# Load order, finer loads and three more idle-time matmuls ahead of the first group norm

### Which function is being tuned?

```python
x = x + L0(_gn(x), ...)   # x: (8, 32, 128, 128) f32
x = x + L1(_gn(x), ...)   # 3x3 convolutions, 8x8 transform, gate
x = x + L2(_gn(x), ...)   # 3x3 convolutions, Haar edge
x = x + L3(_gn(x), ...)   # two 3x3 convolutions of summed experts

def _gn(v, G=32, eps=1e-05):   # mean and variance of each channel of each image
    return ((g - m) / jnp.sqrt(s + eps)).reshape(v.shape)

def L0(x):
    q = conv2d(conv2d(x, q_w, 0), q_dw, 1, groups=c)           # 1x1, then 3x3 depthwise
    kv = conv2d(conv2d(x, kv_w, 0), kv_dw, 3, groups=2 * c)    # 1x1, then 7x7 depthwise
    k, v = kv[:, :c], kv[:, c:]
    out = ifft2(fft2(patches8x8(q)) * fft2(patches8x8(k))).real
    return conv2d(layernorm_c(out) * v, proj_w, 0) + proj_b
```

### What was edited?

The image's second half is loaded as four single chunks (before: one part of two chunks and two single ones). The constants are issued ahead of the last two chunks (`n1 == CH - 1` is the part of chunk 6) instead of behind the image. The upper halo is issued behind the first part of the q matrices instead of ahead of it. Nine `keep_warm` calls stand ahead of the first group norm instead of six. No other statement changes.

```diff
-RAW_PARTS = (0, CH // 4), (CH // 4, CH // 2), (CH // 2, 3 * CH // 4), (3 * CH // 4, CH - 1), (CH - 1, CH)
+RAW_PARTS = ((0, CH // 4), (CH // 4, CH // 2)) + tuple((n, n + 1) for n in range(CH // 2, CH))
...
             for (n0, n1), land in zip(RAW_PARTS, raw_land):
+                if n1 == CH - 1:
+                    sp.dma_start(const[:, :], const_in).then_inc(const_land, 16)
                 sp.dma_start(xs[:, BANK * n0:BANK * n1], bands_in[:, HALO * W + BANK * n0:HALO * W + BANK * n1]).then_inc(land, 16)
-            sp.dma_start(const[:, :], const_in).then_inc(const_land, 16)
-            sp.dma_start(xs_top, bands_in[:, 0:HALO * W]).then_inc(raw_above, 16)
 
             at = N_BASIS + N_QTOEP // 2
             sp.dma_start(region(0, at), qtoep_in[:, 0:at]).then_inc(qtoep_land, 16)
+            sp.dma_start(xs_top, bands_in[:, 0:HALO * W]).then_inc(raw_above, 16)
...
             pe.wait_ge(tk_zero, 1)
-            keep_warm(GNB, 6)
+            keep_warm(GNB, 9)
             group_norm(0)
             make_tq()
```

### What did one profiled run look like?

One profiled execution on the slowest core, in us unless ns is written; L12 is line 12 of the kernel. 1 busy time (PEld: TensorE's weight loads), 2 busy tenths in 40 slices (PEclk: granted clock), 3 DMA queues, 4 the chain that ended last, 5 costly groups with the idle time before them and its releaser, 6 DMA issues.

```text
span 333.6 us, 8486 instructions; the slowest of 8 cores (332.0 to 333.6 us)
## 1 busy us (share of the span) xinstructions
PE 311.4 (93%) x3638; PEld 199.9 (60%) x3638; DVE 204.1 (61%) x400; ACT 158.1 (47%) x279; POOL 97.4 (29%) x133
## 2 busy tenths in 40 slices
PE   8399999988989999879997999999999999999996
PEld 3299998976878997366675343334533335434443
DVE  2740626057988937878510952995899699840355
ACT  1156169789666877636626003500386500485100
POOL 1250155125411414866300005000450185540000
PEclk9879999999999999989999999999999999999999
DMA  7999000004100000600342000550006400034233
GB/s 171 294 288 247 22 2 2 2 2 179 75 1 4 2 4 2 164 2 3 90 103 48 2 0 2 126 136 0 2 17 147 100 0 2 3 84 113 67 126 128
DMA packets 8391, 23.02 MB, mean 69 GB/s; under 512 B 1406, under 2 KB 2942, under 8 KB 7710
## 3 DMA queue, kind: packets, MB, share of 16 engines
q1 hardware_dynamic: 8306, 22.35, 25.1%
q0 software_dynamic: 48, 0.13, 0.1%
HBM read 11.94 MB, written 2.10 MB: 42 GB/s over the span
## 4 chain that ended last, share of the span: by engine, by line
PE 73%; DVE 9%; ACT 7%; DMA 4%; issue 2%; POOL 2%; SPq 1%; POOLq 0%
PE ps L630 38%; PE ps L509 9%; PE ps L645 6%; PE ps L550 5%; ACT arena L864 4%; DMA arena<-q_toeplitz 3%; DVE arena L1136 2%; PE ps L768 2%; PE ps L517 2%; PE ps L486 2%; PE ps L472 2%; ACT arena L869 1%; PE ps L568 1%; PE ps L619 1%; DVE small L1121 1%
## 5 line engine op out<-in xcount | busy, mean ns | idle before, releaser
L630 PE MATMUL ps<-arena,late 128*32 128x512 f32 (+3 forms) x840 | 84.2, 556 | 0.2
L630 PEld LDWEIGHTS ps<-arena,late 128*32 128x32 f32 x840 | 33.3, 108 | 49.3 <-issue 46.8
L1111 DVE TENSOR_TENSOR arena<-ps,arena 64x256 f32<-64x256 f32 x64 | 27.1, 423 | 28.2 <-ACT arena L864 27.7
L630 PE MATMUL ps<-arena,l3w 128*32 128x512 f32 (+3 forms) x432 | 41.7, 546 | 0.2 <-DVE arena L1089 0.2
L851 ACT ACTIVATE arena<-ps 112x512 f32<-112x512 f32 (+2 forms) x56 | 31.9, 594 | 18.9 <-PE ps L509 9.5
L846 ACT ACTIVATE arena<-xs,small 128x512 f32<-128x512 f32 (+2 forms) x27 | 18.1, 755 | 45.2 <-DVE small L1079 45.2
L509 PE MATMUL ps<-data,arena 128*112 128x128 f32 (+1 forms) x320 | 36.3, 274 | 0.2 <-DVE arena L1174 0.2
L509 PEld LDWEIGHTS ps<-data,arena 128*112 128x112 f32 (+1 forms) x320 | 35.2, 172 | 1.7 <-issue 1.6
L550 PE MATMUL ps<-arena,tk 112*64 112x128 f32 (+3 forms) x320 | 31.6, 253 | 2.0 <-ACT arena L869 1.9
L630 PEld LDWEIGHTS ps<-arena,l3w 128*32 128x32 f32 x432 | 19.4, 108 | 22.9 <-issue 22.3
L864 ACT ACTIVATE arena<-ps 32x512 f32<-32x512 f32 (+1 forms) x48 | 28.2, 587 | 8.3 <-PE ps L550 7.3
(11 more groups left out here) (136 smaller groups left out, 450.5 us busy)
## 6 DMA issues: line engine op xcount, KB each, us to landing
arena<-arena SPq DMA_DIRECT2D x48, 132.0 KB, 2.4
xs<-x_rows SPq DMA_DIRECT2D x1, 2048.0 KB, 8.6
arena<-arena SPq DMA_DIRECT2D x16, 119.0 KB, 2.3
arena<-k_toeplitz SPq DMA_DIRECT2D x1, 1568.0 KB, 17.2
xs<-x_bands SPq DMA_DIRECT2D x3, 512.0 KB, 7.2
out<-xs SPq DMA_DIRECT2D x3, 512.0 KB, 2.7
late<-late_weights SPq DMA_DIRECT2D x1, 1376.0 KB, 26.7
tv<-v_table SPq DMA_DIRECT2D x1, 896.0 KB
```

What stands on the lines that cost most here:

```text
L630: last = nc.tensor.matmul(ps[C * r:C * (r + 1), n if bank is None else bank, W * q.start:W * q.stop], w[:, r, dx, :], buf[:, q0 + q.start: ...
L1111: last = nc.vector.tensor_tensor(part, bank[NF * s:NF * (s + 1)], part, ALU.mult)
```

### How fast was the old version?

| | |
|---|---|
| time, median of 3 | 335.46 us (335.16 to 335.96) |
| the profiled execution, its own time / span of its slowest core | 335.39 / 333.6 us |
| granted TensorE clock, every core | 0.985 |
| PE / DVE / ACT / POOL busy | 93% / 61% / 47% / 29% |
| first part of the q matrices (464 KB): issued, issue to landing | 4.88 us, 10.7 us |
| second part (400 KB): issued, issue to landing | 6.38 us, 12.0 us |
| q table, 32 matmuls (L472) | 15.63 us on, 6.31 us |
| first windows (L509) begin | 21.78 us |
| first patch convolution (L550) begins | 46.40 us |

### Faster or slower?

About level: a run takes 0.41% less time than it did.

The kernel after takes 334.35 us (median of 7 runs), against 335.46 us before: ratio 0.9959, 95% interval 0.9946 to 0.9973. (Ratios in this text are not quotients of two medians; here that would be 0.9967.) In a second set of runs the ratio of the same two kernels was 0.9965 (0.9954 to 0.9977). Ratios, core counts and medians of cores leave out the few executions that were slow as a whole, such as one of the kernel before with 378.34 us.

A forecast was written before the change was run, and what follows sets the result against it. TensorE was taken to bound the kernel, so starting the windows earlier reaches the end one for one. Gains of 1.7 us (clock holds, two to one likelier) or about 0.7 us (falls) led to 333.9 us, range 333.1 to 335.4.

The forecast's parts named there:

- If the clock holds, 1.7 us are gained; if it falls all the same, 0.7 us.: At the q table: six more keep-warm instructions fill TensorE to 12.3 us; clock held gains 1.7 us, fallen about 0.7 us.
- the forecast's 18.4 us: Second half of the q table's matrices lands at 6.38 + 12.0 = 18.4 us; two more banks end at 20.1 us.
- the second case: Clock falls all the same: the q table runs from 15.0 us at the low rate, about 0.7 us gained.
- the way to the other side: Clock falls across the table's second half too, and group norm comes over 0.5 us later, holding up the windows: 336.2 us.
- two chances in three: Clock holding at the q table held likelier, two to one, with 0.8 us of work in the idle from 12.3 to 15.0 us.
- The matrices: Ahead of the q table: moving the 192 KB upper halo, at 340 GB/s, brings its matrices 0.6 us forward, to about 15.0 us.
- Group norm 0.5 us later, and off the path: Later last chunk delays group norm some 0.5 us; its last matmul ends at 14.6 us, still ahead of the table's 15.0 us.
- The wait between the halves as a risk to the clock: Inside the q table: the new wait before the second half of the matrices may cost some of the held-clock case; no size given.

### Why was the prediction right, and where it was not?

The prediction said 333.9 us (333.1 to 335.4) and faster; the kernel took 334.35 us against 335.46 us. The direction and the range hold, and most of the mechanism; three steps do not, and that the total came so near is in part luck.

**The main cause.** TensorE's clock was at 1.2 GHz on all eight cores as the q table began: it had fallen between 11.4 and 14.1 us, in the idle ahead of the table and the small matmuls in it, and stayed down for 6.8 us. The change fills part of that idle and brings the matrices forward. In the profiled execution the clock then stays up on four of eight cores, whose windows start at 18.6 to 19.1 us; on three it is down for 3.4 us, and they start at 20.0 to 20.4 us; on core 7 it is down from 16.2 to 23.0 us, and they start at 21.98 us. Before they started at 20.3 to 21.8 us. The parts alone show it. The three extra calls alone kept the clock up on four of eight cores and took 334.68 us against 335.21 us, with an interval that reaches 1; the new load order alone kept it up on none, started the table 1.0 us earlier and took 334.8 us. Ratios of 0.9985 and 0.9983 make 0.0032 together, near the 0.0041 and 0.0035 measured for both. With two more calls between the matmuls of group norm the clock fell at the table on no core, and the time was 0.9952 of before.

**"If the clock holds, 1.7 us are gained; if it falls all the same, 0.7 us."** This is the step that failed: the sum was made on one core, and its two cases were taken as cases of the kernel. In the profiled execution both came side by side. On the four cores whose clock held, the windows start at 18.9 us on the mean, 2.2 us ahead of the mean before (21.1 us): more than forecast, since the second half of the matrices lands at 16.7 to 17.2 us on them, and the forecast's 18.4 us was that of one of the latest cores. On the three cores with a fall of 3.4 us they start about 0.9 us earlier, near the second case. On core 7 they start 0.9 us later than the mean before; there the fall reached across the second half of the table, which the prediction had named as the way to the other side. The time is that of the slowest of eight cores, and two chances in three for one core are small for eight at once: in all twelve runs of the change that count the slowest core had a mean clock of 0.990, though 35 to 43% of the cores ran at 1.00. On one chip with both kernels the slowest core gained 0.9 us (332.8 to 331.9 us, medians over the runs). The median core gained 1.75 us there (332.15 to 330.4 us); that this is near the forecast's 1.7 us is luck, as it mixes cores with and without a fall and holds what the next paragraph tells.

**What the slowest core gained in the profiled execution was not in the table at all.** Its windows start at 21.98 us (21.78 before). It ends 1.0 us earlier because a second fall of the clock, at 143 to 151 us in block 0's end, is missing on it; that fall is worth some 1.4 us (287.0 to 287.4 us from the first patch convolution to the end on the 13 cores with it, 285.6 to 286.2 us on the three without). The prediction did not have it. It struck eight of eight cores before and five of eight after.

**The matrices.** Forecast 0.6 us earlier, from 192 KB at 340 GB/s, to 15.0 us. The first part landed at 14.4 us on the mean of the cores against 15.4 us before, and the table started at 14.5 us against 15.4 us, 0.9 us earlier. The term was sized too small. At the 270 GB/s that core 1 moved before at 7.2 to 9.8 us, 192 KB are 0.7 us; the rest stays open. The second half landed at 18.4 us on core 7, as forecast, at 17.6 us on the mean, and did make a wait between the halves, 0.9 us on core 4, at full clock.

**Group norm 0.5 us later, and off the path.** Right in size: its scale is computed at 15.3 us on the mean of the cores, 14.8 us before. Right too that it is off the path, but for one core: on seven of eight the table starts within 0.1 us of the landing of its matrices, while on core 1 they had landed at 14.39 us and the table started at 14.87 us, behind the last group norm matmul (14.62 us). What the prediction put at nothing is the issue of the loads: the finer split adds one load ahead of the matrices. With the constants and the chunks put back as they were, and the halo and the calls kept, the matrices were issued 0.5 us earlier, landed 0.6 us earlier, the table started 0.6 us earlier, and the ratio was 0.9951, against 0.9965 for the whole change on the same chip; the intervals overlap, so a cost in the total is not shown, and no gain from these two parts either.

**The wait between the halves as a risk to the clock.** One call put in that wait left five of eight cores with a fall, which had begun before the call on all five. With the idle ahead of the table filled, waits of 1.0 to 2.5 us in it cost no clock. So the idle ahead decides. With the halo and the calls alone one core fell only after a wait of 1.97 us inside the table; whether that wait did it was not tested.

**Left open:** why a core is struck and its neighbour with nearly the same idle is not, and why the second fall is rarer after the change. The Trainium skill ("TensorE: Matmul & The Clock Gate", section "What's actually happening") says that the hardware watches activity in windows that run freely and do not restart with the kernel. The traces fit: before, the falls begin at times that differ by 2.7 us between cores of one execution (11.4 to 14.1 us). And the two falls of a core keep a distance of their own: on all 28 cores that have both, in six profiled executions of five kernels, the second begins 126.3 us after the end of the first, to 0.02 us, while the first patch convolution of the same cores begins anywhere from 43.8 to 46.6 us. So when a fall can begin does not follow the kernel's instructions. No run here moved the kernel against those windows, so that this is what picks the cores is not shown.

### What carries over to other kernels?

Where eight cores do the same work and the time is that of the slowest, ask of a clock that may or may not fall on how many cores it falls, not whether; here a fix that worked on half of the cores moved the median core by 1.75 us and the slowest by 0.9 us. Fill the idle where it is: two calls between the group norm matmuls removed the fall at the table from all eight cores, where three more at the end of the row ahead had removed it from four. That the time follows is less sure: 0.9952 of before against 0.9959 and 0.9965, with intervals that overlap. When a load is split for an earlier start, count its issue too: one load more in the queue ahead of the matrices had them issued 0.5 us and landed 0.6 us later.

### What was not expected of the hardware?

The fall need not come in the idle, it can come well behind it: on core 7 TensorE had resumed at 14.48 us and worked on the table from 14.99 us at a granted clock of 1.00, and the clock fell at 16.2 us (0.79 in the window from 15 to 17 us), inside continuous work. A wait seen next to a fall is therefore not its cause without a test. Each fall of these traces at the table lasted 3.4 or 6.8 us and no other time, with every kernel, so that what it costs depends on how much work it happens to cover: on core 7 the windows started 0.2 us later than on the slowest core before, with the same 6.8 us at the low clock. And a stretch that nobody touched, at 143 to 151 us, changed its clock on three of eight cores.
